# A four-layer graph and expert network: the eight-bit stage rewritten, its weight prepared earlier, and part of the attention projections moved to the vector engine

**Trace summary.** The page is one execution under the profiler, slowest core; times in us unless marked ns, Lnnn a source line. Parts: engine busy times, 40 slices in busy tenths (PEclk is TensorE's granted clock), DMA queues, the critical chain, the costliest instruction groups (busy, mean ns, idle before and its releaser), DMA issues. The chain is left out here.

```text
span 608.2 us, 10499 instructions
## 1 busy us (share of the span) xinstructions
PE 511.4 (84%) x2813; PEld 376.7 (62%) x2814; DVE 430.8 (71%) x936; ACT 295.3 (49%) x541; POOL 117.3 (19%) x233
## 2 busy tenths in 40 slices
PE   2699999997647999999999999478299999999233
PEld 2456666666634566666666666278288888888122
DVE  4978888844383566666666666193889999995796
ACT  1834334325703333444444444214888888885351
POOL 2300000003027471244444444200000000000011
PEclk9989999996557999999999999755799999999656
DMA  8833448405609832122222222352111111100003
GB/s 288 335 139 138 161 184 293 193 1 178 179 3 302 268 130 78 53 87 87 87 87 86 84 87 72 115 205 87 69 70 70 59 57 57 69 35 1 0 5 133
DMA packets 37110, 70.42 MB, mean 116 GB/s; under 512 B 4347, under 2 KB 29698, under 8 KB 34274
## 3 DMA queue, kind: packets, MB, share of 16 engines
q1 hardware_dynamic: 31226, 58.59, 28.1%
q0 software_dynamic: 3792, 10.39, 4.8%
q10 hardware_dynamic: 2072, 1.20, 0.6%
HBM read 40.86 MB, written 18.83 MB: 98 GB/s over the span
## 5 line engine op out<-in xcount | busy, mean ns | idle before, releaser
L926 PE MATMUL PSUM<-ARENA,SMALL 128*128 (+1 forms) x252 | 95.1, 501 | 0.0
L826 ACT ACTIVATE SMALL<-SMALL 128x192 f32<-128x192 f32 x63 | 28.7, 456 | 106.1 <-DVE SMALL L1122 106.1
L1122 DVE TENSOR_SCALAR SMALL<-PSUM,SMALL 128x192 f32<-128x192 f32 x63 | 30.0, 477 | 64.4 <-PE PSUM L927 64.4
L948 PE MATMUL PSUM<-ARENA,SMALL 97*128 (+1 forms) x252 | 71.3, 405 | 1.4 <-ACT SMALL L809 1.4
L364 PE MATMUL PSUM<-ARENA 128*128 128x512 f16 x256 | 60.4, 391 | 6.1 <-ACT ARENA L311 6.1
L763 POOL DMA_INDIRECT token_y<-SMALL x47 | 46.0, 979 | 93.5 <-ACT SMALL L816 91.5
L1352 PE MATMUL PSUM<-XLN,ARENA 128*128 128x256 f32 x256 | 61.4, 383 | 0.0
L926 PEld LDWEIGHTS PSUM<-ARENA,SMALL 128*128 128x128 f32 x252 | 44.4, 197 | 18.0 <-issue 1.8
L948 PEld LDWEIGHTS PSUM<-ARENA,SMALL 97*128 97x128 f32 x252 | 42.8, 189 | 15.7 <-issue 12.4
L1352 PEld LDWEIGHTS PSUM<-XLN,ARENA 128*128 128x128 f32 x256 | 46.8, 193 | 5.2
L364 PEld LDWEIGHTS PSUM<-ARENA 128*128 128x128 bf16 x256 | 25.6, 100 | 34.8 <-issue 9.3
(11 more groups left out here) (271 smaller groups left out, 1064.9 us busy)
## 6 DMA issues: line engine op xcount, KB each, us to landing
ARENA<-adj SPq DMA_DIRECT2D x16, 1024.0 KB, 4.8
ARENA<-EDGES SPq DMA_DIRECT2D x16, 512.0 KB, 2.9
slot_x<-ARENA SPq DMA_DIRECT2D x6, 1032.0 KB, 13.4
ARENA<-L_ffn_expert_w SPq DMA_DIRECT2D x4, 1536.0 KB, 11.6
SMALL<-slot_x SPq DMA_DIRECT2D x47, 129.0 KB, 2.1
ARENA<-token_y SPq DMA_DIRECT2D x8, 512.0 KB, 6.8
ARENA<-L_ffn_expert_w SPq DMA_DIRECT2D x4, 768.0 KB, 13.5
X<-x SPq DMA_DIRECT2D x4, 512.0 KB, 7.5
```

Of the source, the lines that this page charges most:

```text
L926: nc.tensor.matmul(ps_h[s], xT[:, s, k, :], of_expert(w1, e, k), start=(k == 0), stop=False)
L948: last = nc.tensor.matmul(ps_y[s], tT[0:rows_, s, k, :], of_expert(w2, e, k, rows_), start=(k == 0), stop=(k == KI - 1))
```

**Starting point.**

| what | value |
|---|---|
| median of three runs | 609.65 us |
| the profiled execution, its own time | 609.93 us |
| its span in the profile | 608.2 us |
| busy: PE, DVE, ACT, POOL | 511.4, 430.8, 295.3, 117.3 us |
| first addition of expert results starts | 395.82 us |
| first attention instruction of the vector engine | 419.44 us |
| first instruction of the eight-bit stage on the vector engine | 568.03 us |
| its scales are known | 574.55 us |
| its last result is written by the vector engine | 604.76 us |
| granted TensorE clock, 400 to 424 us | 0.50 of full speed |
| granted TensorE clock, 424 to 440 us | 0.71 |
| granted TensorE clock, 560 to 568 and 576 to 600 us | 1.00 and 0.50 |

**Task.**

```python
def _layernorm(x, axis=-1, eps=1e-05):
    m = jnp.mean(x, axis=axis, keepdims=True)
    v = jnp.var(x, axis=axis, keepdims=True)
    return (x - m) / jnp.sqrt(v + eps)

def _L0_ffn_ref(x, ...):                       # x: 2048 x 256; E = 16 experts, K = 2
    h = xf @ shared_w1 + shared_b1
    z = swiglu5(h, ...) @ shared_w2 + shared_b2
    gate_probs = jax.nn.softmax(xf @ gate_w + gate_b, -1)
    w, idx = jax.lax.top_k(gate_probs, K)
    ...
    y = jnp.einsum('ne,end->nd', cw, oe)
    return (y + z).reshape(shape)

def _L1_gnn_ref(inlayer, adj_mat, W1, w2, b2, w3, b3):    # HID = 128
    in_fts = jnp.einsum('ne,he->nh', inlayer, W1)
    f_1 = in_fts @ w2 + b2[0]
    f_2 = in_fts @ w3 + b3[0]
    logits = f_1[:, None] + f_2[None, :]
    adj_f = adj_mat.astype(jnp.float32)
    logits = adj_f * logits
    bias_mat = -1000000000.0 * (1.0 - (adj_mat > 0).astype(jnp.float32))
    coefs = jax.nn.softmax(jax.nn.leaky_relu(logits, NEG_SLOPE) + bias_mat, axis=1)
    return jax.nn.relu(coefs @ inlayer)

def _L1_ffn_ref(x, weight):                    # weight: 256 x 256
    x_amax = jnp.max(jnp.abs(x2d))
    x_scale = FP8_MAX / jnp.maximum(x_amax, 1e-12)
    x_fp8 = jnp.clip(x2d * x_scale, -FP8_MAX, FP8_MAX).astype(jnp.float8_e4m3fn)
    w_amax = jnp.max(jnp.abs(weight))
    w_scale = FP8_MAX / jnp.maximum(w_amax, 1e-12)
    w_fp8 = jnp.clip(weight.T * w_scale, -FP8_MAX, FP8_MAX).astype(jnp.float8_e4m3fn)
    res = jnp.matmul(x_fp8.astype(jnp.float32), w_fp8.astype(jnp.float32).T)
    return (res * (1.0 / x_scale * (1.0 / w_scale))).astype(x.dtype)

x = x + _L0_gnn_ref(_layernorm(x), adj, ...)
x = x + _L0_ffn_ref(_layernorm(x)[None], ...)[0]
x = x + _L1_gnn_ref(_layernorm(x), adj, ...)
x = x + _L1_ffn_ref(_layernorm(x)[None], L1_ffn_weight)[0]
```

**Patch.** The eight-bit stage's weight is loaded on ScalarE's DMA queue during the experts (it was loaded at the start of attention) and is scaled and rounded by the vector engine before the expert results are added; its scale no longer goes through the last stage. The projections of the first six pairs of tiles stay on TensorE and are copied to `f_raw`; those of the last four tiles are made by the vector engine with multiply-and-reduce instructions against `u_wide`, made by two new matmuls. The two reductions over the weight leave the attention stage, and its last ScalarE steps get a small square root. In the last stage the chain up to the scales is rewritten with fewer links and one matmul in place of two transposes and a matmul, rounding takes a ScalarE instruction (absolute value) and two vector instructions per part in place of five vector instructions, ScalarE has three slots and works three parts ahead, and every result is added by the vector engine. GpSimd has no work left there. Cut; longer removed stretches are those of the listing above.

```diff
     CONST_WORDS = 1176
 
     mem["weight8"] = mem["ARENA"][:, ARENA_WORDS - KD * D:]
+    W8_WORDS = KD * D // 2
+    mem["w8"] = mem["ARENA"][:, ARENA_WORDS - KD * D - W8_WORDS:ARENA_WORDS - KD * D].bitcast(BF16)
+    mem["free_words"] = ARENA_WORDS - KD * D - W8_WORDS
...
     mem["gate_w"], mem["gate_b"] = const.take(F32, KD, E), const.take(F32, E, rows=1)
     mem["gate_in"], mem["weight8_in"] = sem("gate_in"), sem("weight8_in")
-    mem["w_extremes"] = const.take(F32, 2)
+    mem["w_unscale"] = const.take(F32, 2)
...
+ROUND_UP = float(2 ** 20 - 2 ** 10)
+ROUND_LEAST = 1.5 * 2.0 ** 14
 
...
                 s = q % 2
+                if isinstance(n, int) and n == NT + 5:
+                    act.dma_start(mem["weight8"].rearrange("p (k d) -> p k d", d=D),
+                                  dram["L1_ffn_weight"].rearrange("(k p) d -> p k d", p=P)).then_inc(mem["weight8_in"], 16)
                 if tail:
...
             act.wait_ge(S["u_summed"], 1)
             nc.scalar.activation(u_cols.rearrange("p k c -> p (k c)"), ps_u[:, 0:2 * KD], ACT.Copy).then_inc(S["u_ready"], 1)
+            act.wait_ge(S["u_summed"], 2)
+            nc.scalar.activation(u_sum, ps_u[:, 8:10], ACT.Copy).then_inc(S["u_ready"], 1)
+            nc.scalar.activation(u_wide.rearrange("p c d -> p (c d)"), bank[4], ACT.Copy).then_inc(S["u_ready"], 1)
 
             def new_xT_out(pair, s):
...
                     act.wait_ge(S["f_summed"], pair - 1)
                 nc.scalar.activation(new_xT[:, s], ps_new_x[s], ACT.Copy).then_inc(S["new_xT_ready"], 1)
 
-            for pair in range(NT // 2):
+            for pair in range(PAIRS):
                 new_xT_out(pair, pair % 2)
-            act.wait_ge(S["u_summed"], 2)
-            nc.scalar.activation(u_sum, ps_u[:, 8:10], ACT.Copy).then_inc(S["u_ready"], 1)
-            act.wait_ge(S["u_ready"], 2)
+            act.wait_ge(S["f_summed"], PAIRS)
+            nc.scalar.activation(f_raw[:, :, 0:2 * PAIRS].rearrange("p c t -> p t c"), ps_f[:, 0:2 * PAIRS], ACT.Copy
+                                 ).then_inc(S["u_ready"], 1)
+            act.wait_ge(S["u_ready"], 4)
 
         @block.tensor
...
             for n in (NT + NS - 2, NT + NS - 1):
                 turn_t(n, n % 2)
                 contract(n, n % 4, expert(n, False), False)
+            pe.wait_ge(S["w8_most_ready"], 1)
+            nc.tensor.matmul(bank[3][:, 0:P], w8_most[:, 2:3].to_broadcast([P, P]), identity, start=True, stop=True
+                             ).then_inc(S["w8_wide"], 1)
             pe.wait_ge(S["att_w_in"], 16 * 5)
             for k in range(KD):
                 last = nc.tensor.matmul(ps_u[:, 2 * k:2 * k + 2], att_w1[:, k * P:(k + 1) * P], att_w23, start=True, stop=True)
             last.then_inc(S["u_summed"], 1)
             pe.wait_ge(S["u_ready"], 1)
             for k in range(KD):
-                last = nc.tensor.matmul(ps_u[:, 8:10], ones, u_cols[:, k], start=(k == 0), stop=(k == KD - 1))
+                nc.tensor.matmul(ps_u[:, 8:10], ones, u_cols[:, k], start=(k == 0), stop=(k == KD - 1))
+            for c in range(2):
+                last = nc.tensor.matmul(bank[4][:, c * D:(c + 1) * D], att_w23[:, c:c + 1].to_broadcast([P, P]), att_w1,
+                                        start=True, stop=True)
             last.then_inc(S["u_summed"], 1)
 
...
                 last.then_inc(S["f_summed"], 1)
 
             turn_new_x(0, 0)
-            for pair in range(1, NT // 2):
+            for pair in range(1, PAIRS):
                 turn_new_x(pair, pair % 2)
                 f_of(pair - 1, (pair - 1) % 2)
-            f_of(NT // 2 - 1, (NT // 2 - 1) % 2)
-            pe.wait_ge(S["f_summed"], NT // 2)
+            f_of(PAIRS - 1, (PAIRS - 1) % 2)
 
         @block.vector
         def _(dve):
...
+            link(nc.vector.tensor_reduce(w8_most[:, 0:1], weight8, AX, ALU.max))
+            link(nc.vector.tensor_reduce(w8_most[:, 1:2], weight8, AX, ALU.min))
+            nc.vector.scalar_tensor_tensor(out=w8_most[:, 2:3], in0=w8_most[:, 1:2], scalar=-1.0, in1=w8_most[:, 0:1],
+                                           op0=ALU.mult, op1=ALU.max).then_inc(S["w8_most_ready"], 1)
+            dve.wait_ge(S["w8_wide"], 1)
+            link(nc.vector.tensor_reduce(w8_scale[:, 0:1], bank[3][:, 0:P], AX, ALU.max))
+            link(nc.vector.tensor_scalar(mem["w_unscale"][:, 0:1], w8_scale[:, 0:1], 1e-12, 1.0 / FP8_MAX, ALU.max, ALU.mult))
+            link(nc.vector.reciprocal(w8_scale[:, 1:2], mem["w_unscale"][:, 0:1]))
+            link(nc.vector.tensor_scalar(w8_v, weight8, w8_scale[:, 1:2], None, ALU.mult))
+            link(nc.vector.tensor_scalar(w8_lift.bitcast(I32), w8_v.bitcast(I32), 0x7FFFFFFF, None, ALU.bitwise_and))
+            link(nc.vector.tensor_scalar(w8_lift, w8_lift, ROUND_UP, ROUND_LEAST, ALU.mult, ALU.max))
+            link(nc.vector.tensor_tensor(w8_sum, w8_lift, w8_v, ALU.subtract))
+            link(nc.vector.tensor_tensor(w8, w8_lift, w8_sum, ALU.subtract))
+
             for c in range(NT // SOME):
                 some = slice(c * SOME, (c + 1) * SOME)
                 dve.wait_ge(y_landed[c], 16 * TOPK)
-                nc.vector.tensor_tensor(x[:, some], x[:, some], y_in[c][:, 0], ALU.add).then_inc(S["half_combined"], 1)
-                dve.wait_ge(S["half_combined"], c + 1)
+                link(nc.vector.tensor_tensor(x[:, some], x[:, some], y_in[c][:, 0], ALU.add))
                 nc.vector.tensor_tensor(x[:, some], x[:, some], y_in[c][:, 1], ALU.add).then_inc(S["combined"], 1)
                 dve.wait_ge(S["combined"], c + 1)
                 for t in range(c * SOME, (c + 1) * SOME):
                     nc.vector.bn_stats(stats[:, t], x[:, t]).then_inc(S["stats_done"], 1)
+            dve.wait_ge(S["u_ready"], 3)
+            for t in range(2 * PAIRS, NT):
+                for which in range(2):
+                    link(nc.vector.tensor_tensor_reduce(out=product, in0=x[:, t], in1=u_wide[:, which], scale=1.0, scalar=0.0,
+                                                        op0=ALU.mult, op1=ALU.add, accum_out=f_raw[:, which, t:t + 1]))
             dve.wait_ge(S["stats_done"], NT)
...
         def _(sp):
             for i in range(2):
                 sp.dma_start(edge_in[:, i], edges[:, i]).then_inc(edge_landed[i], 16)
-            sp.dma_start(mem["weight8"].rearrange("p (k d) -> p k d", d=D),
-                         dram["L1_ffn_weight"].rearrange("(k p) d -> p k d", p=P)).then_inc(mem["weight8_in"], 16)
             with sp.Fori(1, NT // 2) as g:
                 for q in range(2):
                     sp.wait_ge(S["s_ready"], g * 2 + (q - 1))
...
             step(NT - 3, 1)
             step(NT - 2, 0, more=1)
             step(NT - 1, 1, more=0)
+            nc.scalar.activation(waited[:, 3:4], mem["ones"][:, 0:1], ACT.Sqrt)
             weighted(NT - 1, 1)
...
             apart = done(nc.vector.tensor_tensor(tmp, me, mo, ALU.subtract))
             twice = done(nc.vector.tensor_tensor(mean, me, mo, ALU.add))
...
             need(between)
             nc.vector.tensor_tensor(var, var, tmp, ALU.add).then_inc(S["var_ready"], 1)
             need(middle)
-            f2_left = done(nc.vector.scalar_tensor_tensor(out=f2_raw, in0=mean, scalar=u_sum[:, 1:2], in1=ps_f[:, :, 1],
+            f2_left = done(nc.vector.scalar_tensor_tensor(out=f2_raw, in0=mean, scalar=u_sum[:, 1:2], in1=f_raw[:, 1],
                                                           op0=ALU.mult, op1=ALU.subtract))
-            f1_left = done(nc.vector.scalar_tensor_tensor(out=f1_raw, in0=mean, scalar=u_sum[:, 0:1], in1=ps_f[:, :, 0],
+            f1_left = done(nc.vector.scalar_tensor_tensor(out=f1_raw, in0=mean, scalar=u_sum[:, 0:1], in1=f_raw[:, 0],
                                                           op0=ALU.mult, op1=ALU.subtract))
             dve.wait_ge(S["sd_ready"], 1)
             inverted = done(nc.vector.reciprocal(rstd, var))
...
             dve.wait_ge(S["split_done"], NTP)
             limit(1, 1)
 
-            dve.wait_ge(mem["weight8_in"], 16)
-            w_most = done(nc.vector.tensor_reduce(mem["w_extremes"][:, 0:1], mem["weight8"], AX, ALU.max))
-            w_least = done(nc.vector.tensor_reduce(mem["w_extremes"][:, 1:2], mem["weight8"], AX, ALU.min))
-            need(w_most)
-            need(w_least)
             step(0, 0, landed=32, first=True)
             step(1, 1, landed=32, first=True)
             with dve.Fori(1, (NT - 2) // 2) as g:
...
+    w8 = mem["w8"].rearrange("p (k d) -> p k d", d=D)
+    SLOTS = 3
+    v, lift = (arena.take(F32, SLOTS, PART * D) for _ in range(2))
+    lifted = arena.take(F32, 2, PART * D)
...
             for h, tiles in enumerate(parts):
-                if h < HELPED:
-                    sp.wait_ge(S["result_ready"], h + 1)
-                else:
-                    sp.wait_ge(S["last_ready"], h - HELPED + 1)
+                sp.wait_ge(S["result_ready"], h + 1)
```

(179 more changed lines are left out.)

70 lines of the change are left out of this document (16 added, 54 removed).

**Forecast.** Stages run one after another, each stage's last wait counting by itself. Savings of 3.1 + 1.1 + 3.1 + 8.3 = 15.6 us, less 0.5 for losses, gave 594.5 us, between 591.5 and 598.5.

**Outcome.** New time over old: 0.9752, so faster.

The changed kernel takes 595.37 us (median of four runs, 594.67 to 596.88) against 610.05 us for the kernel before (four runs, 609.63 to 612.78): ratio 0.9752, 95% interval 0.9723 to 0.9782. The forecast was 594.5 us.

The account below looks back on a forecast made before the run.

Parts of the forecast that it names:

- The combination stage: Adding expert results, before attention: two pairs of tiles fewer on TensorE, stage ends at about 415.7 us, 3.1 us less.
- Attention: Attention stage: two weight reductions of 0.68 us each leave, ahead of work the first exponential waits for; 1.1 us less.
- The chain to the scales: Eight-bit stage, start to scales: short chain, single matmul and one combined scaling take 3.4 instead of 6.5 us, 3.1 less.
- The loop: Eight-bit stage, scales to last result: two vector passes instead of five, no GpSimd; 21.9 instead of 30.2 us, 8.3 less.
- Losses: Weight's DMA issue on ScalarE's queue during the experts, and looser overlap: 0.5 us taken off the gain.
- The rival: ScalarE's loop: ten table loads of 1.28 us, plus attention some 6 us longer; about 613 us, slower-by-over-0.5% chance 0.03.

**Why the prediction was right in its time and where its steps missed.**

The time before was 610.05 us, the forecast 594.5, the measured time 595.37 us. The sign and the size held, but that the sum came out within 1 us is partly luck: two steps were too small by 0.9 and 1.6 us, and three others gave 1.2, 0.4 and 1.5 us less than was counted.

- **Main cause.** The vector engine bounded the last stage of the kernel (busy for 28.3 of the 30.2 us between the scales and the last result), and most of its work went away: rounding now takes two vector passes per part instead of five. The stage shrank from 36.73 to 24.15 us, 12.6 of the 14.4 us between the two profiles. Four pieces make it up. Putting the five rounding passes back into the new kernel lengthened the stretch behind the scales by 6.4 us (602.14 us in all), about 1 of them by a slower TensorE in the tail. Taking GpSimd out of the old kernel, which also let its first results be added between the roundings, shortened it by 1.55 us. The short chain up to the scales gave 2.7, read from the two profiles; no run changed it alone. What is left, 1.9 us (28.66 less 26.76), lies between the old kernel without GpSimd and the new one with five passes, in which the weight is ready and ScalarE runs three parts ahead; these two were not taken apart.
- **The combination stage: mechanism right, size too small (3.1 us forecast, 3.96 measured).** The step said that TensorE, at the lower clock level, set the end and that eight products of 0.55 us on the vector engine would end at about 415.7 instead of 418.8. One took 0.46 us. With all projections back on TensorE the stage took 23.81 us instead of 19.66, and the kernel 599.69 us.
- **Attention: the step that failed (1.1 us forecast, nothing measured).** It said that the vector engine fills the stage and that 1.36 us of reductions stand ahead of work that the first exponential waits for, so that most of it would come off. In the kernel before, the first exponential started at 435.71 us and TensorE's loop at 437.95, and the reductions only at 438.72. The loop is TensorE's: it begins 18.5 us into the stage with or without the reductions and runs at 7.82 us per tile without a gap, and the vector instruction behind the reductions had to wait 0.93 us for ScalarE once they were gone. With the reductions put back, in a single run, the stage took 148.87 us instead of 148.70. The vector engine's busy share (29.26 of 30 us in a stretch of the loop, 470 to 500 us, before) was read as a bound; TensorE was busy for 30.00 of the same 30 us.
- **The chain to the scales: 3.1 us forecast, 2.7 measured.** The stretch takes 3.80 us where 3.4 was counted; the single matmul in it took 0.79 us.
- **The loop: mechanism right, size too small (8.3 us forecast, 9.86 measured).** It said that two passes instead of five and no GpSimd would leave ScalarE with about 16.7 us as the fullest engine. It was busy 16.3 us of 20.4. Making its absolute value twice added 3.8 us to its busy time and 3.5 us to the stretch, so it does pace the loop. The stretch was counted too long by 1.5 us; part of that is TensorE, which got the higher clock level for the last products: the last 12 product records took 1.57 us instead of 2.34.
- **Losses: 0.5 us forecast, 2.03 us more up to the first addition measured, and not shown to be the change's.** Kernels that are the same up to there start the addition at 395.82 and 399.13 us with the old weight preparation, and anywhere from 395.99 to 399.15 with the new one. Most of that spread has arisen by the fifth of the mixture's 63 tiles: between its fourth and fifth product TensorE took 3.06 us where it had the higher clock level and 5.85 us where it had the lower one. In the two profiles compared, 0.75 us of the 2.03 had arisen by the fifth tile and 0.93 us arose in the last one, where the granted clock fell to 0.50 of full speed, from the 2.4 to the 1.2 GHz level, and four matmuls took 2.06 us instead of 1.13; in three of four other profiles with the same weight preparation they took 1.13 us there, in the fourth 1.90. The Trainium skill (TensorE: Matmul & The Clock Gate, Part 1: The HAM clock gate) says that activity holds the clock up and idle time lets it fall; the trace agrees in so far as the last tiles leave TensorE gaps of 0.71 us each before the fall, but the same gaps stand in the profiles where the clock held.
- **The loss that was forecast did not show.** It was to come from issuing the weight's DMA on ScalarE's queue during the experts. The expert tile at which it is issued took 3.33 us instead of 3.06 in this profile, but 3.06 in four of five others with the same issue, and 3.39 in a kernel that has no such issue (the one before without GpSimd in the last stage).
- **The rival did not come.** The strongest way to a slower kernel was a function table load at each change between scaling and absolute value. ScalarE's 26 instructions of the loop ran with no load between them. The Trainium skill (ScalarE: Activation LUTs, Table sets: the hidden batching unit) says that tables are loaded as named sets of functions and not one by one; the trace agrees. Nor did attention run longer at a lower TensorE clock: over its first part the granted clock was 0.71 of full speed in both profiles (424 to 440 us before, 422 to 438 after), and the stage took 148.70 us against 148.59.

**What to carry to other kernels.**

Where two engines look full, take work off the one without a gap: 1.36 us taken off the vector engine at the start of TensorE's gapless loop were worth nothing, while two pairs of tiles taken off TensorE in a stage that it ended were worth 4 us. When passes are folded, ask which engine is next: here ScalarE became the pace, and 3.5 us of vector work put back fitted into the vector engine's gaps behind the scales at no cost. A sum of stages can come out right by misses that cancel, so compare it stage by stage, and compare starts across kernels that are the same up to that point before calling a shift a cost.

**What the runs showed of the hardware.**

- While GpSimd ran an addition of two on-chip operands, the vector engine's instruction beside it was stretched by somewhat less than the time that the two ran side by side: 1.37 instead of 0.43 us and 1.64 instead of 0.69 with one tensor input (1.1 us side by side each), 3.32 instead of 1.22 with two (2.25 us side by side). With GpSimd out of the stage they all had their short times. The Trainium skill (GPSIMD Engine Reference, Key points) says that GpSimd shares its on-chip memory interfaces with the vector engine, and that vector instructions with two such inputs or in a two-port mode contend with it; the trace agrees for the one with two inputs, and does not show in which mode the others ran. The stretch of 4.9 us in all was nearly paid for by the work that GpSimd took over, so removing it gave 1.55 us and not 4.9.
- A multiply-and-reduce of 256 columns took 0.41 to 0.43 us and 0.46 us per link with its accumulator read (0.08 us), against 2.29 us at 2048 columns.
- The level of TensorE's clock at the same instruction differs between runs of the same program part: at the last expert tile four matmuls took 1.13, 1.90 or 2.06 us. From 200 to 210 us, with TensorE busy throughout, the granted clock was 1.00 of full speed in the profile of the kernel before and 0.68 in that of a kernel that is the same up to there, and the fifth product of the mixture followed the fourth after 3.06 and 5.85 us.
